# A one-word memset on GpSimd behind each indirect gather that no sum follows

## The diff under test

Behind every gather that has no sum behind it, GpSimd writes zero to one float per partition of a new scratch tile. Each such write increments a semaphore, and waits until the write before it has incremented it. One word per partition and row of an attention tile is shared to make room: its fifth row is dropped and its second row is used again.

```diff
-FLIGHT = ("indices_ready", "weights_done", "landed0", "landed1", "landed2", "rows_summed", "rows_used",
+FLIGHT = ("indices_ready", "weights_done", "landed0", "landed1", "landed2", "rows_summed", "rows_used", "nudged",
...
+        self.nudge = sb("nudge", [P, 1])
...
             if behind and j in STEPS:
                 self.weigh(pool, n - 1, STEPS.index(j))
+            else:
+                if self.nudges:
+                    pool.wait_ge(s["nudged"], self.nudges)
+                pool.memset(self.nudge[:, :], 0.0).then_inc(s["nudged"], 1)
+                self.nudges += 1
...
-            al = osb("a_al", [P, 5, H])
+            al = osb("a_al", [P, 4, H])
...
-                    link(dve.tensor_scalar(al[:, 4, :], al[:, 3, :], -8.0, None, ALU.mult))
+                    link(dve.tensor_scalar(al[:, 1, :], al[:, 3, :], -8.0, None, ALU.mult))
```

More of the change, by code:

```diff
@@ L116, in open @@
         self.loads = 0
-        self.chosen = self.sums = self.finishes = 0
+        self.chosen = self.sums = self.finishes = self.nudges = 0
         self.read_after = {}
@@ L1417, in correction @@
                     act.activation(table[:, HALF - P + HALF * (i % 2):HALF + HALF * (i % 2)], k.up[:, :], ACT.Copy,
-                                   scale=al[:, 4, G * (f // 2) + hh:G * (f // 2) + hh + 1]).then_inc(s["table_ready"], 1)
+                                   scale=al[:, 1, G * (f // 2) + hh:G * (f // 2) + hh + 1]).then_inc(s["table_ready"], 1)
                 if variant == 2:
@@ L1471, in _ @@
                 if variant == 2:
-                    link(dve.tensor_scalar(al[:, 4, :], al[:, 3, :], -8.0, None, ALU.mult))
+                    link(dve.tensor_scalar(al[:, 1, :], al[:, 3, :], -8.0, None, ALU.mult))
                     dve.tensor_tensor(slope[:, :, :], k.ident[:, :].unsqueeze(1).broadcast_to([P, H, P]),
-                                      al[:, 4, :].unsqueeze(2).broadcast_to([P, H, P]), ALU.mult).then_inc(s["weights_ready"], 1)
+                                      al[:, 1, :].unsqueeze(2).broadcast_to([P, H, P]), ALU.mult).then_inc(s["weights_ready"], 1)
                     dve.memset(table[:, :], 0.0).then_inc(s["weights_ready"], 1)
```

## The program it belongs to

```python
x = x + 0.5 * _L3_ffn_ref(_layernorm(x, axis=-1), ..., L3_ffn_expert_v, L3_ffn_W_out, ...)
x = x + _L3_attn_ref(_layernorm(x, axis=-1), L3_attn_input_weights, L3_attn_output_weight)
x = x + 0.5 * _L3_ffn_ref(_layernorm(x, axis=-1), ..., L3_ffn_expert_v, L3_ffn_W_out, ...)
```

## The kernel as it stood

| | before |
|---|---|
| median of three runs | 13085.03 us |
| profiled execution, its own time | 13072.1 us |
| span of its trace | 13070.2 us |
| GpSimd (POOL) busy | 9005.3 us, 69% |
| VectorE (DVE) busy | 6235.0 us, 48% |
| TensorE (PE) busy | 4854.5 us, 37% |
| ScalarE (ACT) busy | 2405.8 us, 18% |
| indirect gathers | 8192, busy 7903.7 us |
| granted TensorE clock, mean share of full speed | 0.65 |

### Profiler output for the unedited kernel

One profiled execution on the slowest core, in us unless ns is written; L12 is line 12 of the kernel. 1 busy time (PEld: TensorE's weight loads), 2 busy tenths in 40 slices (PEclk: granted clock), 3 DMA queues, 4 the chain that ended last, 5 costly groups with the idle time before them and its releaser, 6 DMA issues.

```text
span 13070.2 us, 91499 instructions
## 1 busy us (share of the span) xinstructions
PE 4854.5 (37%) x25608; PEld 2490.5 (19%) x25608; DVE 6235.0 (48%) x22280; ACT 2405.8 (18%) x3237; POOL 9005.3 (69%) x8872
## 2 busy tenths in 40 slices
PE   6788247714820477024820477014810000110000
PEld 3334114212310142013310242012410000100000
DVE  5556774686674355086683445086682000282000
ACT  3244013411400134011400234011400000000000
POOL 0000477777777777777777777777777777777777
PEclk8789568856955688556955688556855555555555
DMA  2101021211200212011200212011100000000000
GB/s 41 32 10 26 10 43 25 34 20 25 34 15 14 46 25 34 14 19 26 34 14 14 46 26 32 14 19 31 28 14 14 17 12 12 16 17 14 12 12 14
DMA packets 439127, 296.39 MB, mean 23 GB/s; under 512 B 190700, under 2 KB 400044, under 8 KB 438380
## 3 DMA queue, kind: packets, MB, share of 16 engines
q0 software_dynamic: 262144, 134.74, 7.1%
q1 hardware_dynamic: 175032, 154.61, 6.9%
q10 hardware_dynamic: 1440, 1.18, 0.0%
HBM read 204.96 MB, written 6.72 MB: 16 GB/s over the span
## 4 chain that ended last, share of the span: by engine, by line
POOL 66%; issue 19%; PE 7%; DMA 5%; DVE 3%; ACT 1%; SPq 0%; ACTq 0%; POOLq 0%; DVEq 0%
POOL got L178 58%; DMA got<-in_L_ffn_expert_v,expert 5%; POOL got L207 4%; POOL got L201 4%; PE ps L1387 1%; PE ps L1370 1%; PE ps L1335 1%; DVE a_part L1489 1%; PE ps L584 0%; POOL merged L215 0%; PE ps L471 0%; PE ps L596 0%; ACT a_ex L1436 0%; PE ps L747 0%; PE ps L343 0%
## 5 line engine op out<-in xcount | busy, mean ns | idle before, releaser
L178 POOL DMA_INDIRECT got<-in_L_ffn_expert_v,expert x8192 | 7903.7, 965 | 4006.4 <-issue 2385.2
L1757 PE MATMUL ps<-ident,merged 128*128 128x128 f32 x128 | 38.0, 413 | 4979.0 <-POOL merged L215 3847.7
L1784 DVE BATCH_NORM_STATS2 p_stats<-p_proj 128x6 f32<-128x256 f32 x64 | 22.1, 412 | 3886.9 <-ACT p_proj L1775 3886.9
L1489 DVE TENSOR_REDUCE a_part<-ps 128x1 f32<-128x512 f32 (+3 forms) x2304 | 1365.6, 640 | 299.2 <-PE ps L1335 292.7
L1436 ACT ACTIVATE a_ex<-ps 128x1024 f32<-128x1024 f32 (+2 forms) x1408 | 1318.2, 965 | 883.9 <-PE ps L1370 620.7
L1335 PE MATMUL ps<-a_ka,a_qa 96*128 96x512 bf16 (+11 forms) x3584 | 997.7, 362 | 285.5 <-DMA a_ka<-a_parts 128.5
L1757 PEld LDWEIGHTS ps<-ident,merged 128*128 128x128 f32 x128 | 21.5, 203 | 4999.4 <-POOL merged L215 3439.6
L1370 PE MATMUL ps<-a_qa,a_ka 99*128 99x512 bf16 (+12 forms) x3584 | 854.1, 330 | 36.8 <-DMA a_qa<-a_mt 24.2
L1768 ACT ACTIVATE p_mT<-ps 128x256 f32<-128x256 f32 x64 | 24.5, 383 | 3953.9 <-PE ps L1757 3953.1
L1387 PE MATMUL ps<-a_ex,a_va 128*32 128x512 f32 (+3 forms) x5632 | 716.3, 581 | 60.0 <-ACT a_ex L1436 59.5
L1595 PE MATMUL ps<-p_keys,p_hT 32*128 32x256 f32 x1024 | 121.3, 613 | 1276.0 <-ACT p_score L1615 1269.5
(11 more groups left out here) (318 smaller groups left out, 10026.4 us busy)
## 6 DMA issues: line engine op xcount, KB each, us to landing
got<-in_L_ffn_expert_v,expert POOLq DMA_INDIRECT x8192
a_qa<-a_parts SPq DMA_DIRECT2D x288, 128.0 KB, 7.2
a_ka<-a_parts SPq DMA_DIRECT2D x288, 128.0 KB, 8.6
e_w<-in_L_ffn_W SPq DMA_DIRECT2D x64, 128.0 KB
e_w<-in_L_ffn_W SPq DMA_DIRECT2D x8, 1024.0 KB
p_wi<-in_L_ffn_W_inT SPq DMA_DIRECT2D x12, 256.0 KB
p_wo<-in_L_ffn_W_outT SPq DMA_DIRECT2D x12, 256.0 KB
x<-in_L_attn_x SPq DMA_DIRECT2D x2, 1024.0 KB
```

The source lines that it names most:

```text
L178: pool.indirect_dma_start(self.got[slot][:, j, :], None, self.a["L3_ffn_expert_v"], bass.IndirectOffsetOnAxis(self.expert[:, i, col:col + ...
L1489: dve.tensor_reduce(dst, bank, AX.X, ALU.max).then_inc(s["freed"], 1)
```

## Expected

The prediction took GpSimd's own stream of gathers to bound the kernel from about 1.4 ms on. 7612 memsets at -0.02 us each were to save about 170 us, giving 12915 us, with a range of 12750 to 13450 us.

## Measured

Run time stayed within half a per cent, up by 0.37%.

The time after the change is 13128.81 us (median of 8 runs, 13124.53 to 13147.28); the kernel before, beside it, took 13084.14 us. The ratio is 1.0037 with a 95% interval of 1.0026 to 1.0048: 45 us slower, where 12915 us and faster was predicted.

The account below looks back on a forecast made before the run.

Parts of the forecast that it names:

- GpSimd's stream of gathers sets the end: From about 1.4 ms on, GpSimd's gathers are the chain ending last, 66% of the span; period changes reach the end almost whole.
- The count of 7612 memsets: Of 8192 gathers, 580 have a sum behind them, 116 half tiles of five, so 7612 memsets are added.
- each memset's wait for the one before is long met: In GpSimd's stream, the memset waited for is over a microsecond old, so its wait should be long met.
- the sum of 12915 us: Forecast time for the whole kernel, with 7612 memsets between gathers saving about 170 us.
- the case in which the write merely fits: Short write inside the 0.30 us between gathers: time stays or rises up to 0.02 us each, to about 13240 us.
- a saving of 0.02 us per memset: Behind gathers without a sum, a memset of 0.088 us costs 0.088 - 0.11 = -0.02 us; 7612 save about 170 us.
- the gap of 0.16 us behind a sum: The next gather follows a sum's end by only 0.16 us, so a 0.46 us sum costs 0.35, 0.11 less.
- stronger rival: 0.30 us needed behind any gather, memset on top: 0.07 to 0.11 us each, 13770 us at 0.09; slower had chance 0.35.
- the moved attention row changes nothing: The attention tile's moved row was put at no effect on the time.

## Review

### Why the prediction was wrong

**The outcome and its main cause.** A one-float memset behind a gather is free and gains nothing, because it fits into time in which the next gather could not have started anyway. Before the change the next gather started 0.305 us behind the end of the one ahead. After it, the memset takes 0.118 us of that and 0.191 us are idle (the memset's record starts 0.004 us ahead of the gather's end), and the median period is 1.249 us in both traces. Three widths show that this is a floor and not a chance sum. With 16 floats the write lasts 0.130 us, the gap behind it shrinks to 0.178 us, and gather to gather stays at 0.305 us. With 64 one-byte elements the write lasts 0.165 us, the gap stops at 0.163 us, and the distance rises by 0.024 us, half of what the write grew. With no engine work between the gathers but a bare semaphore increment, the gap was 0.305 us again. And where a one-float memset lasted unusually long, up to 1.20 us, the next gather still started 0.305 us behind the gather ahead, in 89 of 95 cases: the gather doesn't wait for the recorded end of a memset. The 0.16 us behind an operation is thus what the medians show, and not a wait for the end of its record.

**What held.** The prediction said that GpSimd's stream of gathers sets the end, so that a change of its period reaches the time almost whole: 7612 writes of 64 elements, with periods 0.031 us longer, are 236 us by that sum, and that kernel took 13359.5 us, 231 us more than the change. The count of 7612 memsets held. So did the step that each memset's wait for the one before is long met: regular periods are as short with it as in the kernel before. The measured time lies inside the predicted range, but that is no merit of the sum of 12915 us: the range reaches up to 13450 us, past the 13240 us of the case in which the write merely fits.

**The step that failed.** The prediction forecast a saving of 0.02 us per memset, 170 us in all. It took the gap of 0.16 us behind a sum as what follows any operation, and so priced a write at its duration less 0.11 us. The shortest sum it rested on lasts 0.46 us, far beyond the floor; an operation of 0.12 us ends inside it. Term by term, per memset: the write lasts 0.118 us at the median instead of 0.088 (+0.030), the gap behind it is 0.191 us instead of 0.16 (+0.031), the gather behind it lasts 0.944 us and not the 0.96 us that follows a sum (-0.02), and the write starts at the gather's end and not 0.01 to 0.02 us behind it (about -0.02). Together they take back the predicted 0.02 us, or 170 us in all. The prediction did name this case, a short write that merely fits inside the 0.30 us, but as the less likely one, and gave a time within 0.2% a chance of only 0.13. Its stronger rival, that the whole 0.30 us are needed and the memset comes on top of them, fails as well: the median period didn't grow. It had 0.35 for slower by over 0.2%, and the measured 0.37% falls there, but by neither of these ways. The rows decided nothing between a gap that follows every operation and a floor that outlasts short ones: both give the same number behind operations of 0.46 us and longer.

**Why it is slower by 0.37% and not equal.** Two small parts add up, and neither is the period. With the memsets left out, but the scratch tile, its semaphore and the smaller attention tile kept, the kernel is already slower by 0.20% (0.11 to 0.30), 26 us. The prediction had put this at nothing: the moved attention row changes nothing, it said, and the moved tiles were not in its sum. One or two bare increments behind each gather, with 59 and 119 more packets of instructions fetched, leave it at 0.23%, so the length of the stream costs nothing that can be measured. In the trace of the kernel without memsets the first gather is 7 us later, and periods that are over by 2 us or more cost 21 us more. Only the first of these is steady: in all seven traces with the three leftovers the first gather is later, by 6 to 9 us, while with two increments the long periods cost 8 us more and not 21. One trace each is no proof that this is where the 26 us go, and which of the three leftovers acts stays open. The rest, about 19 us, comes with the memsets; a kernel with the same writes of one float in a larger tile, timed beside the same runs of the kernel before, took 18 us more than the one without memsets. It agrees with the late starts: 58 gaps in front of a gather are 0.35 to 0.45 us longer with the memsets, worth 22.5 us, against 1 before and 3 without memsets. Whether the memset or its wait for the one before brings them was not tried, what holds these gathers up was not found, and since the intervals of 1.0037 (1.0026 to 1.0048) and 1.0020 (1.0011 to 1.0030) overlap, the split is approximate.

**What the trace can't show.** What fills the 0.305 us is in no row. The Trainium skill, "Perfetto Trace Analysis", section "DMA Instruction — SWDGE (GPSIMD)", says that the profiler ends such an instruction when the last of GpSimd's two descriptor-generating cores has written its last descriptor, and that these cores finish the instruction later. The traces here agree in so far as the next gather waits 0.305 us behind that end with nothing recorded in between; whether it is this ending that it waits for, no run here shows.

### What to carry to other kernels

Where the gap between two instructions of one kind is longer than the gap behind a third, putting the third between them need not win the difference: ask whether the long gap starts at the first one's end, and whether the filler outlasts it. A fixed cost that is read behind long operations is extrapolated to short ones only together with the floor that they may end under; varying the filler's length on the chip, one size under and one over, tells the two apart. And a change that adds a tile or moves others is timed once without its instructions, since here what was left (a scratch tile, a semaphore and a smaller attention tile) moved the time by 0.20%.

### What the runs showed beyond that

- By an estimate from these traces, GpSimd has about 0.305 - 0.16 = 0.145 us of room behind an indirect gather in this kernel. Work that has to be done anyway and is that short could be put there without delaying the next gather, but 16 or 64 elements instead of one made the gather behind the write longer, 0.951 to 0.952 us instead of 0.944, which one float in an equally large tile did not (0.945 us). The cause is open.
- A semaphore increment on its own between two gathers left the median period at 1.250 us, and two left it at 1.249 us, as before.
- A one-float memset's record stretched from 0.118 to as much as 1.20 us where VectorE was busy; that one lay in a VectorE copy of 1.23 us. The next gather started on time all the same.
- 7612 added instructions are 0.49 MB in 59 more packets of the instruction queue, which is 64 bytes an instruction; 15224 are 119 packets. Neither can be seen in the time.
- With memsets in the stream some 60 gathers more start 0.39 us late. From 10.8 ms on, where the trace is quietest, there are 14 of them, most about 150 us apart; without memsets, or with increments in their place, there is none.
